# A bound on the indirect DMAs of a mixture-of-experts kernel: indices beyond it are skipped

**Profiler page.** One profiled execution on the slowest core, in us unless ns is written; L12 is line 12 of the kernel. 1 busy time (PEld: TensorE's weight loads), 2 busy tenths in 40 slices (PEclk: granted clock), 3 DMA queues, 4 the chain that ended last, 5 costly groups with the idle time before them and its releaser, 6 DMA issues.

```text
span 622.2 us, 8730 instructions
## 1 busy us (share of the span) xinstructions
PE 496.4 (80%) x2646; PEld 230.0 (37%) x2646; DVE 371.3 (60%) x599; ACT 210.3 (34%) x345; POOL 332.9 (54%) x348
## 2 busy tenths in 40 slices
PE   1489998406973999999898899898899799979804
PEld 1347868303531333333333233333333233323303
DVE  4842377798861666666565566566566565655516
ACT  1753205700000444444344344343434343434301
POOL 7000013700007577777777777777777777777430
PEclk9879896555555999999999999999999999999955
DMA  8520003042025332332423232323233332343048
GB/s 191 117 52 1 25 24 136 22 179 107 0 93 206 77 114 84 111 120 73 122 75 118 76 118 77 118 81 112 77 117 103 91 99 94 106 89 75 13 165 252
DMA packets 39043, 60.82 MB, mean 98 GB/s; under 512 B 20464, under 2 KB 25584, under 8 KB 38640
## 3 DMA queue, kind: packets, MB, share of 16 engines
q1 hardware_dynamic: 28784, 44.45, 21.0%
q0 software_dynamic: 10240, 16.13, 11.3%
HBM read 23.78 MB, written 13.76 MB: 60 GB/s over the span
## 4 chain that ended last, share of the span: by engine, by line
PE 38%; POOL 25%; DVE 14%; issue 12%; DMA 9%; ACT 2%; SPq 0%; POOLq 0%; DVEq 0%; ACTq 0%
POOL loop_mem L421 14%; PE ps L1030 11%; POOL y_rows_of_picks L427 11%; PE ps L1044 6%; PE ps L997 6%; DMA loop_mem<-token_rows,gather_idx 6%; PE ps L929 2%; PE ps L952 2%; PE ps L1015 2%; PE ps L917 1%; PE ps L969 1%; PE ps L918 1%; DMA arena<-x_dram 1%; DMA g_mat<-y_rows_of_picks 1%; DVE x_tile L770 1%
## 5 line engine op out<-in xcount | busy, mean ns | idle before, releaser
L519 ACT ACTIVATE loop_mem<-ps 128x512 f32<-128x512 f32 x195 | 116.5, 597 | 287.0 <-PE ps L1030 287.0
L421 POOL DMA_INDIRECT loop_mem<-token_rows,gather_idx x156 | 150.6, 966 | 113.6 <-DVE scatter_idx L765 63.5
L791 DVE TENSOR_TENSOR a_mat<-loop_mem,ps 128x512 f32<-128x512 f32 x195 | 134.1, 688 | 129.2 <-ACT loop_mem L519 124.9
L1030 PE MATMUL ps<-x_tile,w_ring 64*128 64x512 f32 x780 | 203.8, 624 | 0.9 <-DVE x_tile L770 0.8
L427 POOL DMA_INDIRECT y_rows_of_picks<-loop_mem,scatter_idx x156 | 152.3, 976 | 57.7 <-issue 45.1
L1044 PE MATMUL ps<-a_mat,w_ring 128*64 128x512 f32 x390 | 126.0, 617 | 1.0 <-DVE h_tail L785 1.0
L1030 PEld LDWEIGHTS ps<-x_tile,w_ring 64*128 64x128 f32 x780 | 68.4, 188 | 102.3 <-DVE a_mat L791 50.4
L1015 PE MATMUL ps<-ident,loop_mem 128*128 128x128 f32 x156 | 25.9, 289 | 41.5 <-DMA loop_mem<-token_rows,gather_idx 41.5
L402 POOL TENSOR_TENSOR g_mat<-a_mat,stat 128x1024 f32<-128x1024 f32 x4 | 7.6, 1900 | 85.0 <-DVE stat L634 85.0
L997 PE MATMUL ps<-g_mat,a_mat 128*128 128x156 bf16 x128 | 37.1, 470 | 14.1 <-DVE a_mat L726 14.1
L1044 PEld LDWEIGHTS ps<-a_mat,w_ring 128*64 128x64 f32 x390 | 23.2, 134 | 67.3 <-issue 43.1
(11 more groups left out here) (160 smaller groups left out, 448.2 us busy)
## 6 DMA issues: line engine op xcount, KB each, us to landing
w_ring<-w_all SPq DMA_DIRECT2D x39, 384.0 KB, 2.7
w_ring<-w_all SPq DMA_DIRECT2D x39, 192.0 KB, 3.3
token_rows<-arena SPq DMA_DIRECT2D x1, 4352.0 KB, 11.7
loop_mem<-L_ffn_w_dram SPq DMA_DIRECT2D x16, 160.0 KB
loop_mem<-token_rows,gather_idx POOLq DMA_INDIRECT x156
y_rows_of_picks<-loop_mem,scatter_idx POOLq DMA_INDIRECT x156, 2.2
arena<-x_dram SPq DMA_DIRECT2D x4, 512.0 KB, 8.3
x_rows<-a_mat SPq DMA_DIRECT2D x1, 2048.0 KB, 6.9
```

The lines of the kernel that those rows point to most:

```text
L421: g.indirect_dma_start(x_rows[j][:, q, :], None, rows_dram, bass.IndirectOffsetOnAxis(ap=gather_idx[:, t, q:q + 1], axis=0)).then_inc(m_x[ ...
L519: a.activation(silu_buf[c % 2], ps[:, 2 * (c % 2), :], ACT.Silu).then_inc(m_s, 1)
L791: v.tensor_tensor(h_buf[c], silu_buf[c % 2], ps[:, 2 * (c % 2) + 1, :], ALU.mult).then_inc(m_hd, 1)
L1030: ins = t_.matmul(ps[:, bank, :], w13_ring[j][k, c * P:(c + 1) * P], x_tile[j][k, :], start=True, stop=True)
```

**Old kernel.**

- median of three runs: 624.3 us
- the profiled execution, its time: 623.92 us
- the profiled execution, its span in the trace: 622.2 us
- PE (TensorE) busy: 496.4 us, 80%
- DVE (VectorE) busy: 371.3 us, 60%
- POOL (GpSimd) busy: 332.9 us, 54%
- ACT (ScalarE) busy: 210.3 us, 34%
- first gather issued, last scatter issued: 186.72 us, 596.53 us

**Computes.**

```python
B, C, H, W = 2, 64, 64, 64          # N = B * H * W = 8192 tokens of C = 64 channels
logits = flat @ router_w.T          # 8 experts
probs = softmax(logits)
topk_probs, topk_idx = top_k(probs, 2)
gates = topk_probs / (topk_probs.sum() + 1e-9), spread over the experts
h = silu(flat @ w1[e].T) * (flat @ w3[e].T)      # 682 hidden channels
out = sum over e of gates[:, e] * (h @ w2[e].T)
t = t + out
```

**Change tried.** All indirect DMAs get a bound, the last valid index, and skip a slot whose index lies beyond it. The indices of empty slots are made accordingly: both the gather's and the scatter's are now `token + trash`, at least K x N = 16,384, beyond either bound. VectorE's line of operations that makes the indices is rearranged: one operation fewer, and the maximum with 0 is gone.

```diff
                 for q in range(NQ):
                     g.indirect_dma_start(x_rows[j][:, q, :], None, rows_dram,
-                                         bass.IndirectOffsetOnAxis(ap=gather_idx[:, t, q:q + 1], axis=0)).then_inc(m_x[j], 16)
+                                         bass.IndirectOffsetOnAxis(ap=gather_idx[:, t, q:q + 1], axis=0),
+                                         bounds_check=N - 1, oob_is_err=False).then_inc(m_x[j], 16)
...
                     g.indirect_dma_start(y_dram, bass.IndirectOffsetOnAxis(ap=scatter_idx[:, t, q:q + 1], axis=0),
-                                         y_rows[j][:, q * C:(q + 1) * C], None).then_inc(m_sc[j], 16)
+                                         y_rows[j][:, q * C:(q + 1) * C], None,
+                                         bounds_check=K * N - 1, oob_is_err=False).then_inc(m_sc[j], 16)
...
-            empty = pick2.rearrange("p h e -> p (h e)")[:, 0:NHI]
...
-            v.tensor_scalar(gather_idx[:, :, :].rearrange("p t q -> p (t q)"), token, 0.0, None, ALU.max)
-            link(v.tensor_scalar(empty, token, 0.0, None, ALU.is_lt))
-            link(v.tensor_tensor(trash, trash, empty, ALU.mult))
-            link(v.scalar_tensor_tensor(token, k_of, float(N), token, ALU.mult, ALU.add))
-            v.tensor_tensor(scatter_idx[:, :, :].rearrange("p t q -> p (t q)"), token, trash, ALU.add).then_inc(s_idx, 1)
+            link(v.scalar_tensor_tensor(trash, token, 0.0, trash, ALU.is_lt, ALU.mult))
+            link(v.tensor_tensor(token, token, trash, ALU.add))
+            v.tensor_copy(gather_idx[:, :, :].rearrange("p t q -> p (t q)"), token)
+            v.scalar_tensor_tensor(scatter_idx[:, :, :].rearrange("p t q -> p (t q)"), k_of, float(N), token,
+                                   ALU.mult, ALU.add).then_inc(s_idx, 1)
```

**Estimate beforehand.** The prediction took GpSimd's issuing of 312 indirect DMAs to bound the kernel, with TensorE close behind. It summed 624.3 + 9 (bound's price) - 5 (skipped slots) - 0.5 (smaller savings), near 628 us, range 607 to 655 us.

**Effect.** The edit cost 1.7% of the run time.

The kernel with the bound took 635.13 us (median of four runs, 634.62 to 635.85) against 624.51 us before on the same chip: a ratio of 1.0171, 95% interval 1.0153 to 1.0189, or 10.6 us slower. The span in the trace grew by the same 10.6 us, from 622.2 to 632.8 us.

The account below looks back on a forecast made before the run.

Parts of the forecast that it names:

- GpSimd's queue bounds the loop: From about 187 to 573 us, GpSimd was said to bound: eight indirect DMAs a tile, 1.27 us each, 10.2 us a tile.
- The 28.7 us of TensorE's waits: TensorE's waits for gathered rows in the loop, said to limit what any saving on GpSimd is worth, with some tail.
- The price of the bound, 0.02 to 0.04 us a DMA: Comparing 128 indices in GpSimd's program was estimated at 2 to 4% of each of 312 DMAs, 6 to 12 us.
- A skipped slot gives back a third of its share of a DMA, 5 us of it on the path: With 18% of slots skipped, GpSimd was to save 18 us, of which 5 us counted because empty tiles come last.
- DMA traffic of empty slots is off the path: The DMA traffic of empty slots was said not to lie on the path; the sum has no term for it.
- 0.5 us from the shorter line of VectorE operations and the last scatter's landing: Saving of 0.5 us: a VectorE operation of about 0.3 us before the first gather, perhaps part of the last scatter's 2.15 us.

**Why the prediction was wrong.**

The direction was right and the size was not: 628 us was forecast, 3.7 us slower, and 635.13 us was measured, 10.6 us slower. The main cause of the outcome is that the bound makes each indirect DMA longer in GpSimd's program, 55 ns for a gather and 17 ns for a scatter, 11.2 us over 156 of each, on a queue that is full; nothing comes back there for the slots skipped.

- **GpSimd's queue bounds the loop: right.** The prediction read 1.27 us for each of eight DMAs, 10.2 us a tile, and said that what is added to one lies on the path almost whole. The tile became 0.27 us longer (10.22 to 10.49 us), and the last gather was issued 10.65 us later. (The 28.7 us of TensorE's waits, by which the prediction limited the saving, are those from 265 us on; from 187 us on it waited 41.5 us.) With half the gathers left out, so that the queue has room, the same longer DMAs cost nothing: 593.94 us with the bound, 594.19 us without.
- **The price of the bound, 0.02 to 0.04 us a DMA: near on average, and by luck.** It was (55 + 17) / 2 = 36 ns; the sum counted 9 us, and 11.2 us were measured. No row stood behind the estimate, and neither kind of DMA lies in its range: a gather pays more, a scatter less. With a bound on both and no index beyond it, the DMAs took 1018 and 990 ns and the kernel 636.13 us, so the price belongs to the bound, whatever the indices are. That it is the comparison of the 128 indices, as the prediction has it, no run shows.
- **A skipped slot gives back a third of its share of a DMA, 5 us of it on the path: wrong, and this is the step that failed.** It gives GpSimd nothing back. A scatter that moved no bytes still took 0.98 us, and DMAs with nothing beyond the bound were 3 ns shorter than with 18% of the slots skipped, not longer. The prediction took the length of the instruction as a sum over slots that move data; it doesn't depend on how many do. Whether it is a sum over all slots or fixed stays open, as every DMA here has 128. The Trainium skill, on the page "DMA: Bandwidth & Descriptors" (section "SWDGE vs HWDGE vs iDMA"), says that for DMAs from GpSimd a program on its cores computes the descriptors and appends them to a ring before a DMA engine moves a byte; the trace agrees so far that bytes fell from 16.13 to 13.29 MB with 10,240 packets in both, and the issuing time didn't fall.
- **DMA traffic of empty slots is off the path: right in the loop, wrong at the end.** In the loop a tile took 10.49 us with the empty slots skipped, and 10.47 us with a bound on both kinds of DMA and no index beyond it. The last gather, whose slots are all empty, lands in 2.15 us when they are skipped and in 4.67 us when they all read row 0, and there TensorE waits for it: in the changed kernel, 2.0 us less passed from the last gather to the first scatter of the last two tiles (2.5 us of landing, less 0.5 us by which that scatter starts later behind the result it waits for). This is what skipping truly returned. The same page of the Trainium skill (section "Anatomy of one DMA — SWDGE (gpsimd) path") gives a DMA from GpSimd a fixed cost of about 2.0 us beside its bytes; the trace agrees, as the last gather of the changed kernel, which skipped all its slots, took 2.15 us to land.
- **0.5 us from the shorter line of VectorE operations and the last scatter's landing: not there.** The operations from the first that makes an index to the last took 1.19 us in place of 1.47 us, about the 0.3 us forecast, but the first gather was issued at 186.71 us (186.72 before). Kernels with the same index operations differ by more: it was 186.32 us with the bound on scatters alone and 187.15 us with half the gathers and no bound. The last scatter landed in 2.12 us (2.15 before). The last two tiles' scatters got 1.4 us longer in all, 1.3 us of it from one gap of 1.60 us in place of 0.30 us, which also stands in the kernels with a bound on scatters alone and with nothing beyond the bound, and not with the bound on gathers alone. Its cause stays open.

The sum with the measured terms, in the span: +10.65 to the last gather, -2.0 to the first scatter of the last two tiles, +1.4 for their issue, +0.6 from the last scatter to the end: 10.6 us.

What stays open: what in a bounded DMA takes the time (the check itself, or the MOVE that stands ahead of each such DMA in GpSimd's queue and of none without a bound), and why a gather grew by 55 ns and a scatter by 17 ns. They differ in direction, in row length and in the bound's value, and these were not tried apart. The two prices don't simply add up either: with the bound on gathers alone the scatters, which had none, were already 11 ns longer, and with it on scatters alone they were 16 ns longer. With the bound on gathers alone the kernel was 7.4 us slower, on scatters alone 5.6 us. In the trace of the latter the span grew by 4.8 us: 2.3 us to the last gather, 0.9 us to the first scatter of the last two tiles, 1.4 us among their scatters and 0.2 us behind them; the other 0.8 us, by which the median of its runs lies above the run traced, isn't placed.

**What to carry to other kernels.**

Where GpSimd issues indirect DMAs back to back, count instructions and not bytes: the option that skips rows spared the DMA engines here, but each DMA still took its full time to issue, and a bound that added 36 ns on average cost 1.7% through 312 of them. An engine shown 54% busy can be the bound; look at its timeline for equal gaps that no other engine ends. In these runs a bound on the indices paid only where the landing was waited for, as at the end (2.5 us of landing), and it cost nothing where GpSimd had room; fewer DMAs paid at once (leaving out 78, which makes the results wrong, took 30 us off).

**What the runs showed of the hardware.**

- An indirect DMA of 128 rows keeps GpSimd for 0.95 us (a gather of rows of 544 bytes) or 0.97 us (a scatter of rows of 256 bytes) without a bound, behind others of its own kind, with 0.30 us to the next.
- The first two DMAs after a change from gather to scatter or back are longer: without a bound 0.99 and 0.97 us against 0.95 us for gathers, 0.99 and 0.98 us against 0.97 us for scatters. With the bound on gathers alone, the scatters behind them took 1.02 and 1.00 us though they carried none, against 0.97 us for the rest: part of the gathers' price shows in the neighbour.
- A bound puts a MOVE of 29 ns into GpSimd's queue ahead of each DMA that has it. Between DMAs back to back the gap stayed at 0.30 us; behind a wait for a result near the end, the first scatter started 0.77 us after it in place of 0.26 us.
- The last gather of the loop, whose slots are all empty, landed in 4.6 to 5.05 us where they all read the same row, and in 2.15 us where they were skipped.
